# A three-stage attention and expert kernel: a row normalisation moved from VectorE to ScalarE, fused routing operations, a third mixture bank, and barriers without the GpSimd drain

## The edit

In the middle stage, the row normalisation ahead of the attention goes from VectorE to ScalarE, with a shift of -mean x rstd that GpSimd makes. The two weights of a token come from exp(logits - largest) summed over the two chosen experts in one fused operation, instead of from the difference of the two largest logits. The place of a token in its expert's list is picked by two fused multiply-and-sum operations out of PSUM; the expert's base address is a further row of the matrix that the rank product multiplies, so that no addition is left for it. The mixture products use three PSUM banks in turn instead of two, and the rank product goes to the end of bank 5. All three blocks end in a barrier without GpSimd's drain.

```diff
-    with nc.Block() as block:
+    with nc.Block(no_gpsimd_drain=True) as block:          # in all three stages

+    MIX_BANKS = (0, 1, 3)
+    RANK_BANK, RANK_AT = 5, NKC * S
+    def mix_bank(t, u, k):
+        return MIX_BANKS[(4 * (t * TURN + u) + k) % len(MIX_BANKS)]

 # SyncE: the bases become row S of cum (cum is now [S + 1, E], ones [S + 1, 128])
-            sp.dma_start(slot_base[:], dram["slot_base"]).then_inc(m["weights_in"], 16)
+            sp.dma_start(cum[S:S + 1, :], dram["slot_base"][0:1, :]).then_inc(m["weights_in"], 16)

 # GpSimd
                 if a:
-                    rstd("ag2", "eps2", "rs2", 0, cnt(t, u - LAG_ATT, 1, 1))
+                    v = cnt(t, u - LAG_ATT, 1, 1)
+                    rstd("ag2", "eps2", "rs2", 0, v)
+                    wait(pool, m["rs2"], v)
+                    wait(pool, m["x2n_rdy"], cnt(t, u - LAG_ATT - 1, 1, 1))
+                    apart(pool)
+                    nc.gpsimd.tensor_scalar(ln_shift[:, 0, :], ln_mv[:, 0, 0:1], ln_rstd[:, 0, :], -1.0, ALU.mult, ALU.mult).then_inc(m["shift2"], 1)

 # TensorE
-                wait(pe, m["acc_rdy"], cnt(t, u, 4, k - 1))
+                wait(pe, m["acc_rdy"], cnt(t, u, 4, k + 1 - len(MIX_BANKS)))
-                        last = nc.tensor.matmul(psum[:, k % 2, 0:GT], ...
+                        last = nc.tensor.matmul(psum[:, mix_bank(t, u, k), 0:GT], ...
+                    wait(pe, m["pick_rdy"], cnt(t, uk - 1, 2, 2))        # ahead of the transposes of probs
-                    nc.tensor.matmul(psum[0:S, 3, 0:E], before[:], chosen[:], start=True, stop=False)
-                    nc.tensor.matmul(psum[0:S, 3, 0:E], ones[:, 0:S], cum[:], start=False, stop=True).then_inc(m["rank_done"], 1)
+                    if o:
+                        wait(pe, m["pT_rdy"], cnt(t, uo, 1, 1))
+                    rank = psum[0:S, RANK_BANK, RANK_AT:RANK_AT + E]
+                    nc.tensor.matmul(rank, before[:], chosen[:], start=True, stop=False)
+                    nc.tensor.matmul(rank, ones[:, 0:S], cum[:], start=False, stop=True).then_inc(m["rank_done"], 1)

 # ScalarE, behind the copy of probsT
+                if a:
+                    xrow = x_res[:, bass.ds(t * TURN + ua, 1), :].rearrange("p o d -> p (o d)")
+                    wait(act, m["shift2"], cnt(t, ua, 1, 1))
+                    apart(act)
+                    wait(act, m["x2nT_done"], cnt(t, ua - 1, 1, 1))
+                    nc.scalar.activation(x2n[:], xrow, ACT.Identity, bias=ln_shift[:, 0, :], scale=ln_rstd[:, 0, :]).then_inc(m["x2n_rdy"], 1)
                 if k:
-                    wait(act, m["gap_rdy"], cnt(t, uk, 1, 1))
-                    nc.scalar.activation(gap_exp[:], gap[:], ACT.Exp).then_inc(m["gexp_rdy"], 1)
+                    wait(act, m["negtop_rdy"], cnt(t, uk, 1, 1))
+                    wait(act, m["pair_rdy"], cnt(t, uk - 1, 1, 1))
+                    nc.scalar.activation(logit_exp[:], logits[:], ACT.Exp, bias=neg_top[:]).then_inc(m["lexp_rdy"], 1)

 # VectorE, in the order of a step
-                    wait(dve, m["rs2"], v)
-                    wait(dve, m["x2nT_done"], cnt(t, ua - 1, 1, 1))
-                    nc.vector.tensor_scalar(x2n[:], xrow(ua), ln_mv[:, 0, 0:1], ln_rstd[:, 0, :], ALU.subtract, ALU.mult).then_inc(m["x2n_rdy"], 1)
-                    nc.vector.tensor_tensor(gap[:], top8[:, 1:2], top8[:, 0:1], ALU.subtract).then_inc(m["gap_rdy"], 1)
+                    nc.vector.tensor_scalar(neg_top[:], top8[:, 0:1], -1.0, None, ALU.mult).then_inc(m["negtop_rdy"], 1)
-                    nc.vector.tensor_scalar(gap_sum[:], gap_exp[:], 1.0, None, ALU.add).then_inc(m["pair_rdy"], 1)
+                    nc.vector.tensor_tensor_reduce(out=unscaled[:], in0=logit_exp[:], in1=chosen[:], scale=1.0, scalar=0.0,
+                                                   op0=ALU.mult, op1=ALU.add, accum_out=weight_sum[:]).then_inc(m["pair_rdy"], 1)
-                    nc.vector.scalar_tensor_tensor(unscaled[:], second[:], gap_exp[:], first[:], ALU.mult, ALU.add).then_inc(m["pair_rdy"], 1)
-                    nc.vector.reciprocal(first_w[:], gap_sum[:]).then_inc(m["pair_rdy"], 1)
+                    nc.vector.reciprocal(first_w[:], weight_sum[:]).then_inc(m["sumw_rdy"], 1)
-                    nc.vector.tensor_tensor(slot_of[:], psum[0:S, 3, 0:E], slot_base[:], ALU.add).then_inc(m["pos_rdy"], 1)
-                    nc.vector.tensor_tensor(cum[:], cum[:], chosen[:], ALU.add).then_inc(m["cum_rdy"], 1)
-                    nc.vector.tensor_tensor(picked[:, 0, :], slot_of[:], first[:], ALU.mult).then_inc(m["pick_rdy"], 1)
-                    nc.vector.tensor_tensor(picked[:, 1, :], slot_of[:], second[:], ALU.mult).then_inc(m["pick_rdy"], 1)
-                    nc.vector.tensor_reduce(slots[:], picked[:], AX.X, ALU.add).then_inc(m["pick_rdy"], 1)
+                    for n, which in enumerate((first, second)):
+                        nc.vector.tensor_tensor_reduce(out=picked[:, n, :], in0=psum[0:S, RANK_BANK, RANK_AT:RANK_AT + E], in1=which[:], scale=1.0,
+                                                       scalar=0.0, op0=ALU.mult, op1=ALU.add, accum_out=slots[:, n:n + 1]).then_inc(m["pick_rdy"], 1)
+                    nc.vector.tensor_tensor(cum[0:S, :], cum[0:S, :], chosen[:], ALU.add).then_inc(m["cum_rdy"], 1)
                     nc.vector.tensor_copy(slots_at[:, uk % ROW_SLOTS, :], slots[:]).then_inc(m["slots_rdy"], 1)
```

More of the change, by code:

```diff
@@ L793, in middle_phase @@
     ln_rstd = sb("ln_rstd", [S, 2, 1], F32)
-    ln_shift = sb("ln_shift", [S, 1], F32)
+    ln_shift = sb("ln_shift", [S, 2, 1], F32)
     x2n = sb("x2n", [S, D], F32)
@@ L805, in middle_phase @@
     place = sb("place", [S, 1], F32)
-    slot_base = sb("slot_base", [S, E], F32)
     before = sb("before", [S, S], F32)
@@ L810, in middle_phase @@
     unscaled = sb("unscaled", [S, E], F32)
-    slot_of = sb("slot_of", [S, E], F32)
     picked = sb("picked", [S, 2, E], F32)
@@ L855, in middle_phase @@
     top8_at = sb("top8_at2", [S, 8], U32)
-    gap = sb("gap", [S, 1], F32)
-    gap_exp = sb("gap_exp", [S, 1], F32)
-    gap_sum = sb("gap_sum", [S, 1], F32)
+    neg_top = sb("neg_top", [S, 1], F32)
+    logit_exp = sb("logit_exp", [S, E], F32)
+    weight_sum = sb("weight_sum", [S, 1], F32)
     first_w = sb("first_w", [S, 1], F32)
@@ L864, in middle_phase @@
         ffn_done accT_done x2nT_done s1_done pT_done o_done x3nT_done route_done
-        x2nT_rdy exp_rdy pT_rdy x3hi_rdy gexp_rdy
+        x2nT_rdy exp_rdy pT_rdy x3hi_rdy lexp_rdy
         acc_rdy x2_rdy st2 ag2 x2n_rdy masked_rdy eb_rdy inv_rdy x3_rdy st3 ag3 x3n_rdy x3lo_rdy
-        lg_rdy top_rdy at_rdy gap_rdy pair_rdy which_rdy comb_rdy chosen_rdy rank_done pos_rdy pick_rdy slots_rdy
+        lg_rdy top_rdy at_rdy negtop_rdy pair_rdy sumw_rdy which_rdy comb_rdy chosen_rdy rank_done pick_rdy slots_rdy
         cum_rdy token_rdy scattered0 scattered1 scattered2 scattered3 x3_out0 x3_out1 pads_out w_in0 w_in1 w_hi_rdy w_lo_rdy rows_set late_in tally_done table
-        eps2 rs2 eps3 rs3 shift3 mask_rdy""".split()
+        eps2 rs2 eps3 rs3 shift2 shift3 mask_rdy""".split()
     m = {n: sem("m_" + n) for n in names}
@@ L904, in steps @@
             step(turns, u, (False, u < LAG_ATT, u < LAG_OUT, u < LAG_ROUTE, True))
-    with nc.Block() as block:
+    with nc.Block(no_gpsimd_drain=True) as block:
         @block.sync
@@ L999, in step @@
                     apart(pool)
-                    nc.gpsimd.tensor_scalar(ln_shift[:], ln_mv[:, 1, 0:1], ln_rstd[:, 1, :], -1.0, ALU.mult, ALU.mult).then_inc(m["shift3"], 1)
+                    nc.gpsimd.tensor_scalar(ln_shift[:, 1, :], ln_mv[:, 1, 0:1], ln_rstd[:, 1, :], -1.0, ALU.mult, ALU.mult).then_inc(m["shift3"], 1)
                 if a:
@@ L1039, in _ @@
             pe.wait_ge(m["consts"], 3)
-            nc.tensor.matmul(psum[:, 0, 0:E], ones[:], gate_counts[:], start=True, stop=True).then_inc(m["share_ps"], 1)
+            nc.tensor.matmul(psum[:, 0, 0:E], ones[0:S, :], gate_counts[:], start=True, stop=True).then_inc(m["share_ps"], 1)
             pe.wait_ge(m["share_rdy"], 1)
@@ L1053, in mixture @@
                     for kc in range(DC):
-                        last = nc.tensor.matmul(psum[:, k % 2, 0:GT], w[:, kc, e, hc * 128:(hc + 1) * 128], x[:, kc, bass.ds(g0, GT)],
+                        last = nc.tensor.matmul(psum[:, mix_bank(t, u, k), 0:GT], w[:, kc, e, hc * 128:(hc + 1) * 128], x[:, kc, bass.ds(g0, GT)],
                                                 start=(n == 0), stop=(n == 5))
@@ L1106, in step @@
                     wait(pe, m["cum_rdy"], cnt(t, uk - 1, 1, 1))
-                    nc.tensor.matmul(psum[0:S, 3, 0:E], before[:], chosen[:], start=True, stop=False)
-                    nc.tensor.matmul(psum[0:S, 3, 0:E], ones[:, 0:S], cum[:], start=False, stop=True).then_inc(m["rank_done"], 1)
+                    if o:
+                        wait(pe, m["pT_rdy"], cnt(t, uo, 1, 1))
```

(55 more changed lines are left out.)

## The program it belongs to

```python
x = x + _L0_xattn_ref(ctx_1024, _layernorm(x, axis=-1), ...)          # first stage
x = x + _L0_ffn_ref(_layernorm(x, axis=-1), gate_w, gate_b, expert_w, expert_b)
x = x + _L1_xattn_ref(_layernorm(x, axis=-1), ctx_1024, ctx_1024, mask)
x = x + _L1_ffn_ref(_layernorm(x, axis=-1), W1, b1, W2, b2, Wg, bg)

def _L0_ffn_ref(...):        # a mixture: all 8 experts, each weighted by how often it was chosen over all tokens
    expert_out = relu(einsum('bsd,ehd->bseh', x, expert_w) + expert_b)
    out = einsum('bseh,e->bsh', expert_out, counts) / total

def _L1_xattn_ref(q, k, v, mask):   # one head, with a mask over the 375 keys
    attn = softmax(q @ k.T * scale + mask * NEG, axis=-1)
    return attn @ v

def _L1_ffn_ref(...):        # the two best of 8 experts for each token
    w, idx = top_k(xt @ Wg.T + bg, 2);  w = softmax(w, axis=1)
    ...
```

## The kernel as it stood

| what | value |
|---|---|
| time before, median of 3 (lowest, highest) | 1163.75 us (1161.45, 1169.98) |
| profiled execution: its own time, span in the trace | 1160.42 us, 1158.6 us |
| mean granted TensorE clock (of full speed) | 0.958 |
| busy, share of the span: TensorE, VectorE, ScalarE, GpSimd | 87%, 71%, 46%, 38% |
| busy in 640 to 720 us (middle stage, of 80 us): TensorE, VectorE, ScalarE, GpSimd | 72.32, 66.90, 24.61, 45.95 us |

### Profiler output for the unedited kernel

The page is one execution under the profiler, slowest core; times in us unless marked ns, Lnnn a source line. Parts: engine busy times, 40 slices in busy tenths (PEclk is TensorE's granted clock), DMA queues, the critical chain, the costliest instruction groups (busy, mean ns, idle before and its releaser), DMA issues. The chain is left out here.

```text
span 1158.6 us, 30759 instructions
## 1 busy us (share of the span) xinstructions
PE 1005.1 (87%) x10536; PEld 703.5 (61%) x10536; DVE 817.8 (71%) x2319; ACT 529.4 (46%) x1055; POOL 439.2 (38%) x616
## 2 busy tenths in 40 slices
PE   3699999999999999974898899999977199999993
PEld 2466666666666666652365555555554178888872
DVE  4478888878777788773678888888876346666652
ACT  1366666666666666552123223233233045555550
POOL 5322222222222222100135555555555435555544
PEclk9999999999999999997999999999987589999997
DMA  4443444344344443201545555445553245555543
GB/s 120 145 141 111 121 119 124 111 124 125 106 124 125 119 118 117 89 3 62 163 133 152 156 159 156 145 147 157 157 161 98 66 96 95 97 96 96 91 62 37
DMA packets 104712, 133.93 MB, mean 116 GB/s; under 512 B 23806, under 2 KB 93902, under 8 KB 104398
## 3 DMA queue, kind: packets, MB, share of 16 engines
q1 hardware_dynamic: 91024, 113.86, 33.5%
q0 software_dynamic: 13536, 18.10, 9.0%
HBM read 93.78 MB, written 38.68 MB: 114 GB/s over the span
## 5 line engine op out<-in xcount | busy, mean ns | idle before, releaser
L631 DVE TENSOR_REDUCE smax<-psum 112x2 f32<-112x750 f32 x256 | 236.7, 936 | 56.9 <-PE psum L355 56.9
L539 ACT ACTIVATE probsT<-psum 125x896 f32<-125x896 f32 x192 | 175.9, 916 | 45.2 <-PE psum L370 45.2
L1473 POOL DMA_INDIRECT out_dram<-y,token_at x70 | 110.3, 1575 | 111.2 <-DMA out_dram<-y,token_at 58.9
L1554 ACT ACTIVATE h<-psum,b 128x256 f32<-128x256 f32 x140 | 58.8, 471 | 97.0 <-PE psum L1501 84.2
L1030 POOL DMA_INDIRECT dispatch_dram<-rows,slots_at x64 | 64.1, 1001 | 95.7 <-DVE slots_at L1333 78.9
L390 PE MATMUL psum<-probsT,v_aug 125*32 125x112 f32 x3072 | 94.5, 264 | 0.0
L1054 PE MATMUL psum<-xT_hi,we_hi 128*128 128x448 f16 x256 | 71.4, 361 | 26.1 <-DVE acc L1222 8.4
L296 POOL TENSOR_TENSOR ctx_lo<-ctxT,ctx_hi 128x750 f16<-128x750 f32 x32 | 51.6, 1613 | 91.0 <-ACT ctx_hi L546 91.0
L355 PE MATMUL psum<-k_stack,q_stack 63*128 63x375 f16 x512 | 83.9, 327 | 1.9 <-DVE smax L631 1.6
L288 POOL TENSOR_SCALAR ln_var<-ln_mv 112x1 f32<-112x1 f32 x32 | 7.1, 223 | 204.6 <-DVE ln_mv L643 204.6
L1222 DVE SCALAR_TENSOR_TENSOR acc<-psum,neg_bias,acc 128x448 f32<-128x448 f32 x112 | 75.7, 677 | 8.7 <-PE psum L1054 8.4
(11 more groups left out here) (215 smaller groups left out, 2410.3 us busy)
## 6 DMA issues: line engine op xcount, KB each, us to landing
ctxT<-in_ctxT_dram SPq DMA_DIRECT2D x64, 375.0 KB, 3.7
k_stack<-k_hi_dram SPq DMA_DIRECT2D x64, 188.0 KB, 2.7
ctx_rows<-in_ctx_dram SPq DMA_DIRECT2D x32, 375.0 KB
rows_e<-dispatch_dram SPq DMA_DIRECT2D x70, 136.0 KB
w_raw<-in_w_dram SPq DMA_DIRECT2D x32, 256.0 KB
k_hi_dram<-k_hi SPq DMA_DIRECT2D x32, 188.0 KB, 2.1
k_lo_dram<-k_lo SPq DMA_DIRECT2D x32, 188.0 KB, 2.0
k_stack<-k_lo_dram SPq DMA_DIRECT2D x32, 188.0 KB, 2.8
```

The lines of the kernel that those rows point to most:

```text
L539: nc.scalar.activation(probsT[:, p, c, hg, :, :, :].rearrange("p k h q -> p k (h q)"), psum[0:KC, 0:2, 0:4 * S], ACT.Exp, scale=float(HD) ...
L631: nc.vector.reduce_max(smax[:, (u - LAG_B) % 2, 2 * (s % 4) + s // 4::PAIRS], psum[0:S, pair_bank(s):pair_bank(s) + 2, 0:KV], AX.X).then_i ...
L1473: nc.gpsimd.indirect_dma_start(dram["out"], bass.IndirectOffsetOnAxis(token_at[:, n % 2, s:s + 1], 0), y[:, n % 2, s, :], None, compute_op ...
L1554: nc.scalar.activation(h[:, c, :], psum[:, 1 + c // 2, (c % 2) * TILE:(c % 2 + 1) * TILE], ACT.Relu, bias=b1[:, c, bass.ds(e, 1)]).then_in ...
```

## Measured

Faster: a run takes 3.3% less time than it did.

The changed kernel takes 1128.38 us (median of 4; 1124.23 to 1131.59) against 1166.87 us for the kernel before in the same comparison: 38.5 us less, ratio 0.9671 with a 95% interval of 0.9613 to 0.9728. The prediction was 1134 us with a range of 1122 to 1148.

A forecast was written before the change was run, and what follows sets the result against it. The prediction took VectorE's queue to bound the 28 middle steps, then TensorE. Middle steps 22, last steps 3 and border 5 us sum to 30: 1163.75 - 30 = 1133.75, rounded to 1134 us, 8 in 10 between 1122 and 1148.

The forecast's parts named there:

- VectorE's queue sets the pace, and TensorE takes over once it is lighter: 28 middle steps: about 1.7 us of some 10 leave VectorE, TensorE becomes the bound; 22 us saved.
- The 0.80 us wait for rstd: VectorE's queue, middle steps: wait for GpSimd's rstd ahead of the 0.41 us normalisation; the change takes both out.
- said to have room: Middle steps: ScalarE and GpSimd take on 0.6 and 0.3 us a step and have room for it.
- The small operations saved count only by their own time: VectorE, middle steps: few small operations saved, counted within the about 1.7 us leaving VectorE.
- TensorE needs 9.29 us, of which the step recovers 0.8 of the 0.96 us of waits: 28 middle steps: period 10.25 us less 0.96 us of waits is 9.29; 28 x 0.8 = 22 us.
- TensorE's recorded waits: TensorE, one middle step: stands for 0.25, 0.44 and 0.27 us, of which 0.8 of 0.96 us counted as recovered.
- A third bank lets TensorE run ahead: Mixture products, middle steps: a third bank lets TensorE run further ahead; no size of its own given.
- The 0.97 us operation is a stall beside GpSimd that the fused form need not repeat: VectorE, middle steps: operation on 8 columns stalls beside GpSimd's 1.16 us w_lo; the fused form need not repeat it.
- The last steps recover 3 us: Last steps without mixture wait for the same rstd; 4 x 0.8 = 3 us recovered.
- The border to the expert stage returns 5 us, the other barriers nothing: Table ready to GpSimd's first scatter: barrier without drain returns 5 of 5.9 us; other barriers count as nothing.

The follow-up runs named there:

- the scatter order: Changed kernel with old routing operations, a step's two GpSimd scatters moved behind both shifts of the next step: 1160.78 us, a step of 10.4 us.

## Review

### Why the time came out below the predicted one, within its range

**The main cause.** The 28 steps of the middle stage with mixture and attention fell from 279.93 to 247.40 us, 10.24 to 8.95 us for one in the steady stretch. That is 32.5 us of the 38.5. The step, before and after, is the length of one loop that closes from one step to the next: token places (slots_at) from VectorE; two scatters on GpSimd; GpSimd's rstd and shift for the next two rows; on ScalarE the normalisation of the row to be routed (rows), and behind it w_hi, the half-precision part of a weight; w_lo, GpSimd's subtraction for the other part; a VectorE operation that w_lo holds until it ends; and the rest of VectorE's queue up to the next token places. In the trace before:

```profile
700.93 0.17 DVE L1333 CAST slots_at<-slots 112x2 uint32<-112x2 f32 x1
```

```profile
701.97 1.05 POOL L1030 DMA_INDIRECT dispatch_dram<-rows,slots_at  x1 [2.82 <-DVE slots_at L1333]
703.33 0.95 POOL L1030 DMA_INDIRECT dispatch_dram<-rows,slots_at  x1 [0.30 <-issue]
704.30 0.25 POOL L984 TENSOR_SCALAR ln_var<-ln_mv 112x1 f32<-112x1 f32 x1
...
706.32 0.27 POOL L1000 TENSOR_SCALAR ln_shift<-ln_mv,ln_rstd 112x1 f32<-112x1 f32 x1 [0.24 <-POOL ln_rstd L986]
...
707.92 1.16 POOL L1013 TENSOR_TENSOR w_lo<-w_raw,w_hi 128x512 f16<-128x512 f32 x1 [0.85 <-ACT w_hi L1174]
```

```profile
706.62 0.60 ACT L1168 ACTIVATE rows<-we,ln_shift,ln_rstd 112x256 f32<-112x256 f32 x1 [0.15 <-POOL ln_shift L1000]
707.13 0.61 ACT L1174 ACTIVATE w_hi<-w_raw 128x512 f16<-128x512 f32 x1
```

VectorE's operation of 0.97 us ends at 709.11, w_lo at 709.08, and the next token places are ready at 711.35, 10.25 us after those at 701.10. The same loop after the change:

```profile
737.62 0.17 DVE L1347 CAST slots_at<-slots 112x2 uint32<-112x2 f32 x1
```

```profile
738.66 1.06 POOL L1039 DMA_INDIRECT dispatch_dram<-rows,slots_at  x1 [0.96 <-DVE slots_at L1347]
740.02 0.95 POOL L1039 DMA_INDIRECT dispatch_dram<-rows,slots_at  x1 [0.30 <-issue]
...
743.59 0.27 POOL L1009 TENSOR_SCALAR ln_shift<-ln_mv,ln_rstd 112x1 f32<-112x1 f32 x1 [0.24 <-POOL ln_rstd L990]
...
745.19 1.16 POOL L1022 TENSOR_TENSOR w_lo<-w_raw,w_hi 128x512 f16<-128x512 f32 x1 [0.85 <-ACT w_hi L1196]
```

```profile
746.57 0.17 DVE L1347 CAST slots_at<-slots 112x2 uint32<-112x2 f32 x1
```

Two stretches of the loop differ between the kernels, here as the median of the middle steps. The rest, with the hand-overs between the engines, takes 3.36 or 3.37 us in all seven, however long the step is; slack at a hand-over would differ from kernel to kernel.

| kernel | first scatter to the end of the second shift | end of w_lo to the next token places | step |
|---|---|---|---|
| before | 4.62 | 2.25 | 10.24 |
| before, normalisation on ScalarE | 5.28 | 0.77 | 9.41 |
| changed, normalisation back on VectorE | 4.61 | 2.12 | 10.09 |
| changed, old routing | 5.25 | 0.78 | 9.39 |
| changed, two banks | 5.21 | 0.39 | 8.96 |
| changed | 5.20 | 0.39 | 8.95 |
| changed, three more operations on GpSimd | 5.87 | 0.39 | 9.62 |

With the normalisation on ScalarE, VectorE loses the wait for rstd and the operation behind it, comes further down its queue before w_lo starts, and a later operation is the one held: 0.77 us of VectorE's work are left behind w_lo in place of 2.25. GpSimd's new shift takes 0.66 us of that gain back. Alone, in the kernel before, the move took the step to 9.41 us and the time to 1145.41. The fused picks shorten the part behind w_lo to 0.39 us, and the step falls to 8.95; with the old routing operations put back it was 9.39 us. With 0.57 us of idle work added on GpSimd between scatters and rstd, it was 9.62 us and the time 15.0 us longer, though VectorE had nothing more to do: the loop has no slack in the changed kernel. That it closes through w_lo is read from the traces: the held operation ends within 0.04 us of w_lo's end in all seven. No run took w_lo out of the loop, but in one step it stood outside: with the normalisation back on VectorE, the operation once started 0.01 us ahead of w_lo and lasted 0.16 us instead of 1.08, and that step took 9.16 us instead of 10.09.

Point by point:

- *VectorE's queue sets the pace, and TensorE takes over once it is lighter.* Right in direction, and only half right in the cause and the end state. The 0.80 us wait for rstd was read as a loss inside VectorE's queue, and not as part of a chain that the same queue had started a step earlier. GpSimd, busy for 54 of 80 us after, and ScalarE were said to have room; by their order both are on the loop. And TensorE comes near, but does not set the step: its first matmul of the scores starts 0.42 us behind the matmul ahead of it, where that was 0.20 us before the change, and it starts at 745.35, when ScalarE's copy of the transposed row is done (745.24). No wait is recorded there, since the record ahead lasts 0.34 us.
- *The small operations saved count only by their own time.* This was missed: they were worth 0.44 us a step, since the picks stand on the loop's last stretch, behind w_lo. Without the move of the normalisation they, and the third bank, brought only 0.15 us.
- *TensorE needs 9.29 us, of which the step recovers 0.8 of the 0.96 us of waits.* This is the term that was mis-sized: 22 us were forecast and 32.5 came. What the step recovers is what the loop lost, 1.29 us, and not TensorE's recorded waits. The step is 8.95 us, 0.34 below the floor that was worked out by taking the recorded waits off the period. A matmul's record goes on while the next one could start (the mixture pairs start 0.38 us apart and last 0.54), so a wait is covered for its first tenths by the end of the record before it, and idle time undercounts it. By the starts of the matmuls the three waits before were 0.40, 0.60 and 0.43 us (0.72, 0.80 and 1.76 us from start to start, against 0.32, 0.20 and 1.33 after), 1.43 and not 0.96. With the 0.22 us still waited for the scores, TensorE's own need is some 8.73 us, an estimate from these starts. The Trainium skill, "Perfetto Trace Analysis", in the section "Tensor Engine Instruction (MATMUL, LD_WEIGHTS)", says that the profiler estimates a matmul's end and does not observe it; this case's records agree, by some 0.47 us over three waits.
- *A third bank lets TensorE run ahead.* Not in these steps: with two banks the step was 8.96 us and the time 1127.59. It gave some 2 us in the steps before the attention starts (29.61 against 31.85 us); in all profiled kernels that stretch took 29.0 to 29.8 us with three banks and 31.7 to 32.3 with two.
- *The 0.97 us operation is a stall beside GpSimd that the fused form need not repeat.* The stall was rightly seen, and it does not hang on the form. The fused one lasted 1.08 us when the normalisation was back on VectorE and w_lo ran beside it (it ended at 706.87, w_lo at 706.85). In the changed kernel it had passed before w_lo started, and the scaling of the weights lasted 0.54 us in its place and ended with w_lo. The Trainium skill, "SBUF — State Buffer", in the section "Who interferes with whom", says that VectorE and GpSimd share a pair of SBUF ports under an exclusive lock: an operation of VectorE with two SBUF inputs, beside a GpSimd instruction that reads SBUF, or one in a mode that uses both ports, blocks for the whole of a GpSimd instruction that came first. The trace agrees in the step in which VectorE's operation started 0.01 us ahead of w_lo and was not held, and on what ends the stall: the addition of two 112x8 tiles lasted 2.20 us, to the end of w_lo, where the scatter order made mask_add and w_lo follow each other, and 0.15 to 0.18 us in the other kernels. It does not agree on who came first there: that addition started at 721.79, beside a scatter (721.33 to 722.27), and was held over mask_add and w_lo, which started after it at 722.30 and 722.79; for this case the measurement decides.
- *The last steps recover 3 us.* They did not: 60.82 us before and 62.49 after. With the normalisation back on VectorE they took 57.06 us, and with the move alone 63.01. So with no mixture to hide it, the path through shift and ScalarE seems to be the longer one. How much of this is the clock was not separated: the granted clock in these steps was 0.71 before, 0.66 after and 0.78 with the normalisation back on VectorE, in part the level of 2.4 GHz and in part that of 1.2.
- *The border to the expert stage returns 5 us, the other barriers nothing.* The trace gave 4.6 us at the border, and 3.9 at the end of the kernel that were not counted. In the time, the plain barriers alone were worth 5.3 us (2.3 to 8.3) on the kernel before; on the changed kernel no difference was measured.

The steps' 32.5, the 2.1 before them, the 1.7 lost behind them and the barriers' 5.3 make 38.2 us, against 38.5 measured. The first stage and the scatters of the expert stage (1.9 us longer in the trace) are left out of this sum: their lengths changed from one profiled kernel to the next whatever was changed, from 542.61 to 552.55 and from 231.32 to 236.49 us.

### What to carry to other kernels

When an engine waits for another a fixed time in each step, follow the chain back through both queues: if it ends at that engine's own work of the step before, the step may be the length of a loop, and small operations, queue order and transfers that nobody waits for count at full price on it. Such a loop can close without a recorded wait, as here, through a small operation that lasts far too long and ends with another engine's. A cheap proof is to add a known delay at a place on the suspected loop where no busy engine is touched: here 0.57 us of work, 0.69 with its gaps, gave 0.67 a step. And a floor worked out by taking recorded waits of TensorE off the period is an upper one.

### What the runs showed of the hardware that was not expected

Moving the scatters so that GpSimd's mask_add and w_lo ran back to back made an addition of 112x8 elements on VectorE last 2.20 us, and the step went from 9.39 to 10.4 us. In these kernels the order on GpSimd decided which VectorE operation was held, and how long.

The first stage, which no edit but the barrier touched, took between 542.61 and 552.55 us in the profiled executions. It goes with the granted clock while the stage fills: at 40 to 50 us it was 0.98 before (542.61 us) and 0.67 after (550.80 us), with the same matmuls in the same order. Of eleven profiled executions, the three with 0.96 to 0.98 there took 542.61 to 543.19 us, and the eight with 0.58 to 0.67 took 545.64 to 552.55. A share of 1.00 is the level of 2.4 GHz and 0.50 that of 1.2, so in the slower ones part of these 10 us ran at the lower level. At 20 to 30 us, ahead of the fall, the clock was 1.00 before and after and TensorE was busy for 7.28 and 7.06 us of 10. That this is also why single executions of one kernel lie up to 12 us apart is likely, but was not tried.
